# Attention, normalisation and experts in one kernel: the steps at which the division, the projection and what follows are placed

## What was changed

Only constants change: the steps at which these pieces of work stand in each engine's program. The request for the reciprocals moves from step 10 to 8, so that it stands ahead of the request for the numerators at 9. The division moves from 12 to 16, projection and residual addition from 15 and 16 to 18 and 19, the statistics from 16 and 17 to 19 and 20, and the later pieces by one step. The router's weights stay at step 31.

```diff
-SLOT_REC_IN = 10
+SLOT_REC_IN = 8
 SLOT_NUM = 9
-SLOT_DIVIDE = 12
-SLOT_PROJECT = (15, 16)
-SLOT_ADD = (15, 16)
-SLOT_STATS = (16, 17)
-SLOT_RSQRT = 20
-SLOT_MEAN = 20
-SLOT_NORM = 22
-SLOT_STORE = 21
-SLOT_X1 = (24, 25)
-SLOT_X1_OUT = (24, 25)
-SLOT_SPLIT = 26
-SLOT_LOWER = 29
-SLOT_ROUTER = 26
-SLOT_ROUTER_IN = 26
-SLOT_CHOICE = (26, 27)
-SLOT_MASK = 27
-SLOT_RANK = 28
-SLOT_RANK_IN = 28
-SLOT_EXP = 28
+SLOT_DIVIDE = 16
+SLOT_PROJECT = (18, 19)
+SLOT_ADD = (18, 19)
+SLOT_STATS = (19, 20)
+SLOT_RSQRT = 21
+SLOT_MEAN = 21
+SLOT_NORM = 23
+SLOT_STORE = 22
+SLOT_X1 = (25, 26)
+SLOT_X1_OUT = (25, 26)
+SLOT_SPLIT = 27
+SLOT_LOWER = 30
+SLOT_ROUTER = 27
+SLOT_ROUTER_IN = 27
+SLOT_CHOICE = (27, 28)
+SLOT_MASK = 28
+SLOT_RANK = 29
+SLOT_RANK_IN = 29
+SLOT_EXP = 29
```

## The program it belongs to

```python
q, k, v = heads(wq, bq), heads(wk, bk), heads(wv, bv)
q, k = _apply_rope(q, cos, sin), _apply_rope(k, cos, sin)
att = softmax(where(causal, einsum('bhtd,bhsd->bhts', q, k) * scale, -inf))
y = einsum('bhts,bhsd->bhtd', att, v).transpose(0, 2, 1, 3).reshape(B, T, C)
x = layernorm(x + y @ wp.T + bp)
probs = softmax(x @ gate_w.T); top_w, top_idx = top_k(probs, 8); top_w /= sum(top_w)
ffn = sum over experts e of w_e * ((u * silu(g)) @ down_w[e].T),  g, u = split(x @ gate_up_w[e].T)
out = layernorm(x + ffn)
```

## Where the time went without the edit

| | before |
|---|---|
| median of three runs, us | 2689.76 |
| the profiled execution's own time, us | 2682.93 |
| its span in the trace, us | 2681.1 |
| TensorE matmul busy, us | 2015.5 (75%) |
| VectorE busy, us | 1614.0 (60%) |
| ScalarE busy, us | 1363.0 (51%) |
| GpSimd busy, us | 1101.3 (41%) |
| mean granted TensorE clock | 0.865 |

### One profiled run, no edit

One profiled execution on the slowest core, in us unless ns is written; L12 is line 12 of the kernel. 1 busy time (PEld: TensorE's weight loads), 2 busy tenths in 40 slices (PEclk: granted clock), 3 DMA queues, 4 the chain that ended last, 5 costly groups with the idle time before them and its releaser, 6 DMA issues.

```text
span 2681.1 us, 57502 instructions
## 1 busy us (share of the span) xinstructions
PE 2015.5 (75%) x17906; PEld 1416.1 (53%) x17906; DVE 1614.0 (60%) x3543; ACT 1363.0 (51%) x2639; POOL 1101.3 (41%) x1110
## 2 busy tenths in 40 slices
PE   5898888888888888878899867777867777777500
PEld 3454455555545444546788746555756556555400
DVE  4787777787777867764455634454525444444543
ACT  2665555556545445546677645444655444444300
POOL 1014544444455545443202334443234444443576
PEclk7999999999999999989999978787878777777755
DMA  5556766667666676655877756766756666566543
GB/s 157 151 179 206 226 221 215 195 220 253 209 200 218 210 244 230 205 170 202 271 227 229 240 170 190 212 212 197 217 178 193 200 189 203 178 198 182 174 126 112
DMA packets 349245, 536.77 MB, mean 200 GB/s; under 512 B 49216, under 2 KB 236000, under 8 KB 346848
## 3 DMA queue, kind: packets, MB, share of 16 engines
q1 hardware_dynamic: 269664, 345.06, 42.3%
q0 software_dynamic: 53760, 159.45, 18.7%
q10 hardware_dynamic: 25536, 28.58, 3.2%
HBM read 288.34 MB, written 263.26 MB: 206 GB/s over the span
## 4 chain that ended last, share of the span: by engine, by line
PE 52%; issue 17%; DVE 11%; POOL 5%; another core or an unknown queue 4%; ACT 4%; DMA 4%; SPq 2%; ACTq 1%; DVEq 1%; POOLq 0%
PE ps L1092 6%; PE ps L1111 5%; PE ps L1094 5%; PE ps L1093 5%; POOL stacks L860 4%; PE ps L998 4%; PE ps L1024 3%; PE ps L973 3%; PE ps L1038 3%; DVE mn L1605 3%; PE ps L1157 3%; PE ps L1159 3%; PE ps L1158 3%; PE ps L1051 2%
## 5 line engine op out<-in xcount | busy, mean ns | idle before, releaser
L1249 ACT ACTIVATE pT<-ps 128x512 f32<-128x512 f32 (+2 forms) x1024 | 699.8, 709 | 599.0 <-remote 243.5
L833 POOL DMA_INDIRECT x_sorted<-xhl,idx x512 | 529.5, 1034 | 672.9 <-DVE xhl L1676 218.5
L860 POOL DMA_INDIRECT stacks<-y_sorted,idx x512 | 498.2, 973 | 525.0 <-issue 143.4
L1092 PE MATMUL ps<-pT,gu_hi 128*128 128x128 f16 (+1 forms) x1792 | 441.9, 261 | 69.8 <-issue 66.5
L1605 DVE TENSOR_REDUCE mn<-ps 128x1 f32<-128x512 f32 (+3 forms) x704 | 418.2, 635 | 106.2 <-PE ps L1000 67.7
L1093 PE MATMUL ps<-pT,gu_hi 128*128 128x128 f16 (+1 forms) x1792 | 440.5, 260 | 46.4 <-issue 46.3
L1094 PE MATMUL ps<-pT,gu_lo 128*128 128x128 f16 (+1 forms) x1792 | 440.4, 260 | 46.2 <-issue 46.0
L998 PE MATMUL ps<-stacks 96*128 96x512 bf16 (+3 forms) x1024 | 274.5, 312 | 58.9 <-DMA stacks<-qk_parts 20.3
L1024 PE MATMUL ps<-stacks 99*128 99x512 bf16 (+3 forms) x1024 | 286.8, 311 | 32.9 <-ACT pT L1249 20.5
L1789 DVE SCALAR_TENSOR_TENSOR vx<-vx,ps 128x512 f32<-128x512 f32 x160 | 110.1, 688 | 250.8 <-remote 173.5
L1092 PEld LDWEIGHTS ps<-pT,gu_hi 128*128 x1792 | 188.8, 105 | 105.0 <-issue 86.9
(11 more groups left out here) (242 smaller groups left out, 3446.6 us busy)
## 6 DMA issues: line engine op xcount, KB each, us to landing
stacks<-qk_parts SPq DMA_DIRECT2D x128, 384.0 KB
y_sorted<-work SPq DMA_DIRECT2D x144, 256.0 KB
y_sorted<-work SPq DMA_DIRECT2D x192, 128.0 KB
qk_parts<-pbuf SPq DMA_DIRECT2D x62, 384.0 KB
x_sorted<-zeros_h SPq DMA_DIRECT2D x132, 144.0 KB
attention<-yev ACTq DMA_DIRECT2D x64, 256.0 KB
qk_parts<-pbuf SPq DMA_DIRECT2D x62, 256.0 KB
pbuf<-x_sorted SPq DMA_DIRECT2D x44, 288.0 KB
```

What stands on the lines that cost most here:

```text
L833: pool.indirect_dma_start(xsort[g][:, :], bass.IndirectOffsetOnAxis(ap=at, axis=0), xhl_rows[:, t, :], None).then_inc(s_scat, 16)
L860: pool.indirect_dma_start(yg[:, r, k, :].bitcast(I32), None, ysort[g][:, :], bass.IndirectOffsetOnAxis(ap=at, axis=0)).then_inc(s_yg[r], 16)
L1092: mmul(o, w_hi[k], x_hi[k], start=k == 0, stop=False)
L1249: return nc.scalar.activation(o, i, f, **k)
```

## Timing with the edit

Slower: a run takes 2.6% more time than it did.

The change made the kernel slower: a median of 2759.72 us (2745.07 to 2777.95) against 2689.88 us before (2673.69 to 2698.78), ten runs each. The ratio is 1.0264, with a 95% interval of 1.0232 to 1.0297. That is 70 us.

The account below looks back on a forecast made before the run. The prediction took TensorE and VectorE together, both running in order, to bound the kernel where the change acts. Its one counted term, 22 us of VectorE's wait ahead of the division, gave 2690 - 22 = 2668 us, range 2648 to 2687.

Parts of the forecast that it names:

- Step 1: Ahead of the division in the attention part: nearly all of VectorE's 26.3 us wait (16.4 transfer, 9.9 issue) goes.
- Step 2: About five sixths of VectorE's 26.3 us ahead of the division, 22 us, comes off the kernel's time, and nothing more.
- Step 3: The reciprocals' request, sent ahead of the numerators' request, no longer waits for VectorE's rotation; given no size of its own.
- Step 4: Projection at steps 18 and 19, without maxima: part of TensorE's 13.4 us and VectorE's 25.1 us goes; nothing added for it.
- Step 5: Pieces after the projection, from the square root on: no term in the sum, only a risk at the mean.
- Step 6: The mean waits 1.04 us for GpSimd's square root in 16 batches: about 2707 us; chance of over 0.5% slower 0.08.

## Afterwards

### Why the prediction was wrong

The forecast was 2668 us, about 22 us faster; the kernel takes 2759.72 us, 70 us slower (ratio 1.0264, 1.0232 to 1.0297).

**The main cause.** The time was lost by moving TensorE's long pieces of the end of a batch (projection and router) and the chain that hangs on each to later steps, where VectorE and ScalarE soon have nothing to do but wait for them; the stall that the change removed was worth nearly nothing. Two parts of the change make the loss. With only the pieces from the square root on moved one step on, the kernel took 2744.97 us where the kernel before took 2715.76 us on the same chip (1.0124, 1.0068 to 1.018); the router and what hangs on it alone make 1.0094 (1.006 to 1.0128). With projection, addition and statistics moved as well, it took 2776.92 us on that chip, 32 us more. The division and the request moved on top of that bring it to the changed kernel, whose ratio is not lower. That these two moves cost the time is shown by the runs; why each costs what it does is in part read from the waits. A batch takes 5.36 us longer: for 2.53 us of it TensorE stands still, and for 2.83 us it is busy longer with the same matmuls, up to 2.1 us of that because its clock is lower for longer (an estimate, worked out in the last section).

**Step 1: nearly all of VectorE's 26.3 us ahead of the division goes.** Right. In the changed kernel VectorE does not wait there at all. One reading behind it was off by half a division: in the batch that was read, the division begins at 623.06 us, and 623.67 us is the start of its second half.

**Step 2: five sixths of it, 22 us, comes back.** This is the step that failed, and it was the whole of the sum. The wait had been read as time of the kernel, because it lay on the chain that ended last and because TensorE followed VectorE into it. But steps 15 to 19, which held the stall, took 17.42 us a batch before and 18.31 us after, and TensorE stood still in them for 4.17 us before and 4.39 us after: other waits took its place. Two runs bear on its price. In the changed kernel with the division and the request put back, the wait was there again (20.3 us), and the ratio was 1.0229 (1.0176 to 1.0283), no higher than without it: with the projection three steps later, the wait is slack. In the kernel before with the division alone moved from step 12 to 14, the wait fell to 5.1 us and the kernel was not faster, ratio 1.0042 (1.0023 to 1.0062); TensorE then waited 24.1 us for the division itself, which stood right ahead of the projection. So neither way gave any of the 22 us.

**Step 3: the request for the reciprocals, put first, no longer waits for VectorE's rotation.** It bought nothing. The reciprocals are asked for 1.8 us sooner, 27.88 us after the batch's start instead of 29.69, and the numerators 1.6 us later. But whichever of the two stands first goes out at about the same time (28.05 us before), so it was hardly the rotation that held the reciprocals, and the last of these transfers lands at 40.19 us (39.25 before). The request moved alone gave 1.0014 (0.9981 to 1.0047).

**Step 4: the projection goes from steps with three and one maxima to steps with none, and part of TensorE's 13.4 us and VectorE's 25.1 us goes with it.** The first went, and with it 13.5 us more that the trace puts down to issue; the second became 31.8 us, TensorE's wait for maxima ahead of their next products rose from 12.5 to 38.6 us, and its wait ahead of the scores, put down to issue, from 9.5 to 28.9. The prediction took a step without maxima for a free step. It is free of work for VectorE, and by the idle times that is the trouble: while TensorE does the projection, VectorE has nothing to read. Before, VectorE stood still for 4.66 us a batch in steps 15 and 16 and for 0.83 us in 17 to 19; now it is 0.38 us and 7.30 us, 2.2 us more in all (waits of over 0.15 us, by TensorE's step in which they end, means of the same 13 batches). What it missed there it seems to do later, with TensorE waiting: 1.49 us a batch at step 23, where there was none.

**Step 5: what hangs on the projection was given no price.** An omission that was nearly half of the loss. The prediction named the later pieces only as a risk at one place and left them out of its sum; moved alone they cost 29 us. The router is the clear part: moved alone by one step it made VectorE wait 24.6 us for it where it had waited 7.7, and ScalarE 33.1 us for the transposition of the maxima, which then stands right behind the router on TensorE, where it had waited 19.8. In one batch VectorE waited 2.47 us for the router at step 27, and 0.55 us at step 26, where it still had maxima to split. The Trainium skill, page "PSUM — Partial Sum Buffer", section "Engine vs sequencer instructions", says that the queues of ScalarE, VectorE and GpSimd are strictly first in, first out. The trace agrees: after its wait of 2.47 us VectorE does the router's copy and the first part of the choice of experts before it reads the next maxima.

**Step 6: the way to the other side, the mean waiting 1.04 us for the square root in every batch, 17 us.** The wait came (11.3 us in 13 times, 0.87 us each), but it was not what set the time. With the mean one step later VectorE's wait was gone and the kernel took 2767.51 us, ratio 1.0277 (1.0238 to 1.0316): TensorE's wait for maxima halved, from 38.6 to 18.1 us, and its wait for exponentials doubled, from 18.0 to 36.3 us. What binds there seems to be the length of the chain from projection over statistics, square root and mean to the norm, which had six steps from its last projection to the norm and now has four. Steps 23 to 25 follow it: with six steps they take 5.63 us, with four 7.52, and 9.32 with three, in a run of the changed kernel with the later pieces put back.

**What stays open.** A theory that the late transposition of the maxima behind projection and router is the cause by itself fell: with the transposition put first in its step the changed kernel became slower still (1.0341, 1.0303 to 1.0378), because VectorE then waited longer for projection and router. Of the 32 us that the moved projection costs, the part in steps 23 to 25 (1.74 us a batch) goes with the short chain; no run moved the norm and what follows three steps on as well, which would have kept the six steps. Of the part in steps 15 to 19 (1.84 us), TensorE stands still for 0.84 us and is busy longer for 1.00, while its mean clock falls from 0.88 to 0.82. Part of the standing still is waits ahead of the scores of step 17 (seven of over 1 us in 13 batches of the changed kernel, 21 us, and none in the kernel before); the trace shows no cause for these.

### What to carry to other kernels

In a schedule where several engines follow one another in order, a wait on the longest chain is worth what the next chain leaves, and a cheap test is to move that wait alone: here 21 of the 26.3 us that VectorE waited went by moving the division two steps on, came back as waits of TensorE, and the time did not fall. In this kernel a long piece of one engine cost least where the others had a backlog to work off. When a piece moves, price everything that hangs on it by the length of the steps it lands in, not by the mean step (here steps 20 to 22 take 3.10 us together, and the mean step 2.35), and look at what stands directly behind it on the same engine.

### What the runs showed of the hardware

TensorE's lower clock is part of the cost, and the prediction had no term for it. These are the windows of batches 2 to 14 of the kernel before, and then of the changed kernel (start and end, length, busy us and instructions of PE, PEld, DVE, ACT and POOL, granted TensorE clock, DMA share, GB/s):

```profile
189.77:1167.53 977.76, 830.95 (x6517) 488.26 (x6516) 753.82 (x1817) 531.05 (x1026) 472.46 (x467) 0.94 0.68 216
```

```profile
187.87:1235.32 1047.45, 867.76 (x6518) 490.53 (x6517) 755.88 (x1817) 536.98 (x1026) 473.83 (x467) 0.92 0.63 202
```

For the same matmuls TensorE is busy for 867.76 us where it was 830.95, and VectorE and ScalarE hardly longer. In these batches of the changed kernel the granted clock stood at its lower level (1.2 GHz, where the upper is 2.4) for 167 us, before for 113 us. A matmul of the projection of 128x256 took 378 ns at the upper level and 634 at the lower (medians in the changed kernel). An estimate from these figures: if each of the 54 us more at half the clock lost half its work, that is at most 27 us in 13 batches, 2.1 us of the 2.83 us that TensorE is busy longer in a batch. The mean clock fell from 0.90 to 0.81 in steps 10 to 14, from 0.87 to 0.84 in 15 to 19 and from 1.00 to 0.93 in 23 to 25, where TensorE now stands still at step 23. In steps 10 to 14 it was as low (0.79) with the request alone moved, on another chip. Most of the rest goes with the moved projection: on that chip the lower level was held for 119 us with only the later pieces moved and for 174 us with projection, addition and statistics moved as well. So the moved projection cost time twice here, in waits and in matmuls that ran slower.

In one batch of the changed kernel TensorE, VectorE and ScalarE stood still at about the same time, and the trace names no releaser that explains it (timeline, one batch):

```profile
732.10 0.56 DVE L1605 TENSOR_REDUCE mn<-ps 128x1 f32<-128x384 f32 x1 [3.75 <-remote]
...
733.54 0.60 ACT L1249 ACTIVATE pT<-ps 128x512 f32<-128x512 f32 x1 [4.46 <-remote]
734.19 0.61 PE L1024 MATMUL ps<-stacks 99*128 99x512 bf16 x1 [4.27 <-issue]
```

This is one of the waits ahead of the scores of step 17 that took the place of the stall in steps 15 to 19. Its cause was not found.
